# Weights and x stored tile by tile in DRAM, and the second piece of x loaded before the scale's rows

### What is the reference?

```
shift, scale, gate, shift2, scale2, gate2 = split(silu(c) @ ada_w + ada_b, 6)
h = layernorm(x) * (1 + scale) + shift
q, k, v = split(h @ qkv_w + qkv_b, 3)
x = x + gate * (softmax(q k^T / sqrt(32)) v @ proj_w + proj_b)
h = layernorm(x) * (1 + scale2) + shift2
x = x + gate2 * (gelu(h @ fc1_w + fc1_b) @ fc2_w + fc2_b)
```

### What was edited?

The host stores each weight as blocks of 512 columns (fc2_w: of 512 rows), each block with a partition's four rows side by side (8 KB), and x as eight pieces of 256 tokens with a partition's two rows side by side (4 KB). The loads move the same bytes to the same places. The two first pieces of x are now loaded before `ada[1]`. The orders of the opening on TensorE, ScalarE and VectorE are changed with it.

```diff
@@ sync
-                sp.dma_start(x_in[h % 2][:, :, :], x_v[:, 2 * h:2 * h + 2, :]).then_inc(x_loaded[h % 2], 16)
+                sp.dma_start(x_in[h % 2][:, :, :], ins["x"][h]).then_inc(x_loaded[h % 2], 16)
-                sp.dma_start(ada[n][:, :, :], ins["ada_w"][n].rearrange("(k p) n -> p k n", p=P)).then_inc(ada_loaded[n], 16)
+                sp.dma_start(ada[n][:, :, :], ins["ada_w"][n]).then_inc(ada_loaded[n], 16)
-                sp.dma_start(w_raw[0][:, half, :], ins["qkv_w"].rearrange("(k p) n -> p k n", p=P)[:, half, D:2 * D]).then_inc(wk_loaded[n], 16)
+                sp.dma_start(w_raw[0][:, half, :], ins["qkv_w"][0][:, half, :]).then_inc(wk_loaded[n], 16)
...
             load_x(0)
+            load_x(1)
             load_ada(1)
-            load_x(1)
             load_wk(0)
             load_wk(1)
             load_ada(0)
...
-                sp.dma_start(w1_raw[n][:, :, :], ins["fc1_w"].rearrange("(k p) n -> p k n", p=P)[:, :, n * D:(n + 1) * D]).then_inc(w1_loaded[n], 16)
+                sp.dma_start(w1_raw[n][:, :, :], ins["fc1_w"][n]).then_inc(w1_loaded[n], 16)
@@ tensor
-            keep_busy(27)
+            keep_busy(25)
             transposes(0)
             keep_busy(2)
             transposes(1)
+            keep_busy(8)
+            transposes(2)
+            keep_busy(2)
             pe.wait_ge(rep_done, KT)
-            keep_busy(4)
             early_ada(0, 1)
+            transposes(3)
             pe.wait_ge(pick_done, KT)
             early_columns(0)
-            transposes(2)
-            keep_busy(2)
-            transposes(3)
-            keep_busy(8)
+            keep_busy(4)
@@ scalar
             upper_h(0)
             upper_h(1)
+            upper_h(2)
             copy_part(0)
-            upper_h(2)
             upper_h(3)
@@ vector
             normalise(1)
+            x_stats(2)
             lower_h(0)
+            x_stats(3)
             lower_h(1)
-            x_stats(2)
-            x_stats(3)
             normalise(2)
             normalise(3)
+            lower_h(2)
+            lower_h(3)
             modulation_column(0, 1)
             modulation_scale(0)
-            lower_h(2)
-            lower_h(3)
@@ host
+    def blocks(a, n):
+        return np.ascontiguousarray(a.reshape(KT, P, n, D).transpose(2, 1, 0, 3))
+
+    shared["ada_w"] = blocks(w["ada_w"], NADA)
+    shared["qkv_w"] = blocks(w["qkv_w"], 3)[[1, 0, 2]]
+    shared["proj_w"] = blocks(w["proj_w"], 1)[0]
+    shared["fc1_w"] = blocks(w["fc1_w"], FT // KT)
+    shared["fc2_w"] = np.ascontiguousarray(w["fc2_w"].reshape(FT // KT, KT, P, D).transpose(0, 2, 1, 3))
```

More of the change, by code:

```diff
@@ L360, in add_pair @@
                                  ALU.add).then_inc(pool_pairs, 1)
-        x_v = ins["x"].rearrange("(t p) d -> p t d", p=P)
         out_v = out.rearrange("(t p) d -> p t d", p=P)
@@ L437, in _ @@
             for n in (1, 2):
-                at = (n - 1) * 2 * D
-                sp.dma_start(w_raw[n][:, :, :], ins["qkv_w"].rearrange("(k p) n -> p k n", p=P)[:, :, at:at + D]).then_inc(w_loaded[n], 16)
+                sp.dma_start(w_raw[n][:, :, :], ins["qkv_w"][n]).then_inc(w_loaded[n], 16)
             load_x(2)
@@ L494, in _ @@
             sp.wait_ge(s_full, HG * NKT * LAST)
-            sp.dma_start(wp_raw[:, :, :], ins["proj_w"].rearrange("(k p) n -> p k n", p=P)).then_inc(wp_loaded, 16)
+            sp.dma_start(wp_raw[:, :, :], ins["proj_w"]).then_inc(wp_loaded, 16)
             sp.dma_start(bp_bc[:, :], ins["proj_b"][None, :].to_broadcast([P, D])).then_inc(tail_loaded, 16)
-            sp.dma_start(xres[:, :, :], x_v[:, 0:TT, :]).then_inc(tail_loaded, 16)
+            sp.dma_start(xres[:, :, :].rearrange("p (h t) d -> p h (t d)", h=2), ins["x"][0:2].rearrange("h p t d -> p h (t d)")).then_inc(tail_loaded, 16)
             def load_w1(n):
-                sp.dma_start(w1_raw[n][:, :, :], ins["fc1_w"].rearrange("(k p) n -> p k n", p=P)[:, :, n * D:(n + 1) * D]).then_inc(w1_loaded[n], 16)
+                sp.dma_start(w1_raw[n][:, :, :], ins["fc1_w"][n]).then_inc(w1_loaded[n], 16)
             def load_w2(n):
-                sp.dma_start(w2_raw[n][:, :, :], ins["fc2_w"].rearrange("(f p) n -> p f n", p=P)[:, 4 * n:4 * n + 4, :]).then_inc(w2_loaded[n], 16)
+                sp.dma_start(w2_raw[n][:, :, :], ins["fc2_w"][n]).then_inc(w2_loaded[n], 16)
             load_w1(0)
@@ L1436 @@
     shared = {name: np.ascontiguousarray(w[name]) for name in _WHOLE}
-    shared["ada_w"] = np.ascontiguousarray(w["ada_w"].reshape(D, NADA, D).transpose(1, 0, 2))
+    def blocks(a, n):
[5 more added lines that the diff above has]
+    shared["fc2_w"] = np.ascontiguousarray(w["fc2_w"].reshape(FT // KT, KT, P, D).transpose(0, 2, 1, 3))
     maps = []
@@ L1444 @@
             **shared,
-            "x": np.ascontiguousarray(np.concatenate([x[b, at:], x[b, :at]])),
+            "x": np.ascontiguousarray(np.concatenate([x[b, at:], x[b, :at]]).reshape(NKT // 2, 2, P, D).transpose(0, 2, 1, 3)),
             "cols": np.ascontiguousarray(vectors.reshape(N_COLS, P).transpose(1, 0)),
```

### What did one profiled run look like?

The page is one execution under the profiler, slowest core; times in us unless marked ns, Lnnn a source line. Parts: engine busy times, 40 slices in busy tenths (PEclk is TensorE's granted clock), DMA queues, the critical chain, the costliest instruction groups (busy, mean ns, idle before and its releaser), DMA issues.

```text
span 489.5 us, 6767 instructions; the slowest of 8 cores (488.1 to 489.5 us)
## 1 busy us (share of the span) xinstructions
PE 474.3 (97%) x2534; PEld 308.8 (63%) x2534; DVE 311.5 (64%) x532; ACT 217.0 (44%) x387; POOL 160.5 (33%) x140
## 2 busy tenths in 40 slices
PE   8899999999999999999999999999999888999997
PEld 8677887787787545444544444543443687888885
DVE  4655568588667977667665866835950784645433
ACT  2444223223211656647655655667783475141210
POOL 1100000000000487667667568768790100000000
PEclk9899999999999999999999999999999979999999
DMA  7947798965044932333063200008103970000002
GB/s 190 306 174 217 220 286 219 288 196 146 23 150 87 189 72 66 65 68 65 2 148 69 65 2 16 9 1 273 31 1 119 239 265 1 0 0 1 0 2 86
DMA packets 26744, 53.31 MB, mean 109 GB/s; under 512 B 3336, under 2 KB 3400, under 8 KB 26712
## 3 DMA queue, kind: packets, MB, share of 16 engines
q1 hardware_dynamic: 26712, 52.88, 39.2%
HBM read 40.93 MB, written 11.03 MB: 106 GB/s over the span
## 4 chain that ended last, share of the span: by engine, by line
PE 85%; DVE 6%; DMA 3%; issue 3%; ACT 2%; POOL 0%; SPq 0%; POOLq 0%; ACTq 0%
PE bank L632 19%; PE bank L743 12%; PE bank L590 12%; PE bank L734 11%; PE bank L887 9%; PE bank L873 8%; PE bank L753 5%; DVE mpart L1144 3%; DMA x_in<-in_x 2%; PE bank L554 2%; PE bank L763 2%; ACT prob L1013 2%; PE bank L573 1%; PE bank L693 1%; PE bank L565 1%
## 5 line engine op out<-in xcount | busy, mean ns | idle before, releaser
L1144 DVE TENSOR_REDUCE mpart<-bank 128x1 f32<-128x512 f32 x256 | 160.6, 682 | 63.4 <-PE bank L590 63.0
L359 POOL TENSOR_TENSOR pair<-prob 128x512 f32<-128x512 f32 x112 | 148.3, 1353 | 99.0 <-ACT prob L1013 98.8
L1013 ACT ACTIVATE prob<-bank 128x512 f32<-128x512 f32 x256 | 132.6, 616 | 76.6 <-PE bank L734 75.5
L590 PE MATMUL bank<-ks,qs 96*128 96x512 f32 x256 | 107.7, 428 | 1.8 <-DVE mpart L1144 0.9
L734 PE MATMUL bank<-qs,ks 97*128 97x512 f32 x256 | 92.3, 408 | 1.6 <-ACT prob L1013 1.1
L590 PEld LDWEIGHTS bank<-ks,qs 96*128 96x128 f32 x256 | 47.7, 188 | 48.4 <-issue 21.1
L743 PE MATMUL bank<-prob,vs 128*32 128x512 f32 x512 | 62.2, 598 | 0.0
L734 PEld LDWEIGHTS bank<-qs,ks 97*128 97x128 f32 x256 | 47.6, 189 | 23.0 <-ACT prob L1013 13.5
L534 POOL TENSOR_TENSOR rstd<-var_eps,minus_half 128x1 f32<-128x1 f32 x20 | 11.5, 573 | 133.0 <-DVE var_eps L1093 133.0
L989 ACT ACTIVATE st<-bank,qkv_b 128x512 fp32r<-128x512 f32 x20 | 13.6, 688 | 44.8 <-PE bank L632 42.8
L743 PEld LDWEIGHTS bank<-prob,vs 128*32 128x32 f32 x512 | 13.8, 109 | 29.3 <-issue 16.5
(11 more groups left out here) (139 smaller groups left out, 649.0 us busy)
## 6 DMA issues: line engine op xcount, KB each, us to landing
ks<-k_dram SPq DMA_DIRECT2D x45, 256.0 KB, 6.3
w_raw<-in_fc_w SPq DMA_DIRECT2D x8, 1024.0 KB, 13.8
k_dram<-st SPq DMA_DIRECT2D x15, 512.0 KB, 5.4
ada<-in_ada_w SPq DMA_DIRECT2D x6, 1024.0 KB, 13.6
x_in<-in_x SPq DMA_DIRECT2D x8, 512.0 KB, 12.3
qs<-q_dram SPq DMA_DIRECT2D x12, 256.0 KB, 8.2
q_dram<-st SPq DMA_DIRECT2D x4, 512.0 KB, 6.9
wk_raw<-in_qkv_w SPq DMA_DIRECT2D x2, 512.0 KB, 12.4
```

Of the source, the lines that this page charges most:

```text
L359: engine.tensor_tensor(pair[pair_slot(s, p)][:, j, :], prob[2 * p % RING][:, j, :], prob[(2 * p + 1) % RING][:, j, :], ALU.add).then_inc(p ...
L590: nc.tensor.matmul(mx_ps[n % NBANK][:, :], qs[s % 3][0:STACK, j, q * P:(q + 1) * P], ks[s % 2][0:STACK, j, c * CH:(c + 1) * CH], start=Tru ...
L1013: nc.scalar.activation(prob[kt % RING][:, j, :], score_bank(HG * n + j)[:, :], ACT.Exp, scale=SCALE).then_inc(exp_done, 1)
L1144: nc.vector.tensor_reduce(mpart[:, jq, c:c + 1], mx_ps[n % NBANK][:, :], AX_X, ALU.max).then_inc(mx_free, 1)
```

### How long did it take before?

| | us |
|---|---|
| time, median of 3 runs (490.7 to 491.25) | 491.24 |
| the profiled execution's own time | 491.27 |
| its span (slowest core; the others 488.1 and up) | 489.5 |
| TensorE matmul busy | 474.3 (97%) |
| VectorE busy | 311.5 (64%) |
| ScalarE busy | 217.0 (44%) |
| DMA: 26,744 packets, 53.31 MB, mean | 109 GB/s |

### What happened to the run time?

New time over old: 1.0029, so close to no change.

| | before | after |
|---|---|---|
| time, median, us | 491.27 | 492.72 |
| ratio, 95% interval | | 1.0029 [1.0021, 1.0038] |
| lowest time, us | 490.45 | 492.14 |
| span of the profiled execution, slowest core, us | 489.5 | 490.3 |

The change costs 1.4 us.

A forecast was written before the change was run, and what follows sets the result against it. The prediction took TensorE to bound the stages the change touches most. The order alone gave about nothing and an earlier first piece of x 0.3 to 0.5 us: 491.2 - 0.4 is 490.8 us, range 489.0 to 492.8.

The forecast's parts named there:

- Transfers bound nothing after the opening: After the opening: TensorE waits for no transfer once its first real products run at 21.1 us; all other loads are hidden.
- The wait for the second piece of x goes: Opening, VectorE: x's second piece, placed ahead of the scale's rows, lands before 11.08 us, removing a wait of about 2.3 us.
- The new order gives about nothing: Opening: the reordered chain reaches the products at 21.0 us, against 21.1 in the old chain.
- third tile at 15.2: Opening: third normalised tile ready at 15.2 us, against 16.1 before, with two lower halves of 0.69 us between the statistics.
- scale at 19.7: Opening: the scale is done at 19.7 us, its product now standing behind the third tile's transposes and ending at 17.4.
- products at 21.0: Opening, TensorE: products can start at 21.0 us, after first quarters of the weights' two halves; 21.1 in the old chain.
- the sum: Opening: statistics and lower halves added from 11.08 us to the third tile at 15.2, then a chain to 21.0.
- the term for the first quarters of the weights: Opening, after the scale: first quarters of the weights' two halves, 0.64 and 0.69 us, from 19.7 to 21.0.
- 0.3 to 0.5 us remains from the first piece of x: Opening: if larger rows land x's first piece half a microsecond sooner, the run gains 0.3 to 0.5 us.
- A half-speed stretch may lie on the scale's chain or the first products: Opening, TensorE clock: with eight fillers moved ahead, a half-speed stretch there could cost 1.5 us, giving 492.7.
- the way to the other side: The clock, strongest way to a slower result, 492.7 us; slower by over 0.2% was given 0.32.
- The change acts through the opening alone: Whole kernel: larger rows in DRAM can shorten the run only through the opening; every other load counted as hidden.

### Why was the prediction wrong?

The prediction was 490.8 us, 0.4 faster; measured were 492.72 us, 1.4 slower. The main cause: with the new orders, TensorE's clock falls to half on some cores while it runs real products; in the kernel before it fell under fillers. In the traced execution four of eight cores have such a stretch, one at 20 us and three in the attention at 161 or 330 us, and they span 489.6 to 490.3 us; the other four span 487.9 to 488.7. The time is the slowest of eight cores, and each of the nine executions counted had a core over 489.95 us. The stretch at 20 us comes from the opening: the new order leaves TensorE waiting for 1.2 us right before the first key products, behind four fillers where the old order ran eight. What brings the later ones is open.

- *Transfers bound nothing after the opening; larger rows help only there.* The first half held: with the new layout and the old orders the kernel took 491.16 us, ratio 0.9991 [0.9979, 1.0003]. The Trainium skill (Perfetto Trace Analysis, DMA Optimizations) says that going from 2 KB to 4 or 8 KB can raise throughput much where a kernel is DMA-bound. Here a block of ada_w landed in 12.2 us after the change, against 13.6 and 12.7 in two traces of the kernel before, and the time of the layout alone did not move beyond the noise.
- *The wait for the second piece of x goes.* Right: the statistics of the third tile began at 10.7 us with no wait on the profiled core, instead of 13.4 on the profiled core before.
- *The new order gives about nothing: third tile at 15.2, scale at 19.7, products at 21.0, or half a microsecond less.* On the profiled core it was 14.6, 19.0 and 20.7, so the sum came out close partly by luck: the third tile was 0.6 us earlier than the sum has it, and the term for the first quarters of the weights, put at 1.3 us, took 1.8. The scale's product now stands behind the third tile's transposes, in one long chain. And the order did cost something: with the new layout in both, and the first statistics at 6.47 us in both, the mean first key product is at 19.99 us with the old orders and at 20.37 with the new.
- *0.3 to 0.5 us remains from the first piece of x.* Wrong. Its statistics started 0.36 us earlier in the mean of the cores, at 6.47 us. But the kernel before, at 6.83, had them at 6.68 when traced again and at 6.36 with fillers added, its loads unchanged, so a gain of this size is not shown. The 0.38 us that the new order costs would have taken it back: the key products start at 20.37 us after the change and at 20.34 before.
- *A half-speed stretch may lie on the scale's chain or the first products and cost 1.5 us: 492.7.* This was named as the way to the other side, and its first half is what happened on some cores. The step that failed is its weight: the prediction priced one stretch on one core and took the undisturbed core for the likeliest case. It did not ask how often one core of eight has it. Of the changed kernel's cores 22 of 72 spanned over 489.95 us, against 7 of 480 before. At 30% a core, an execution of eight cores without one would be the exception, by estimate about one in eighteen.
- *The change acts through the opening alone.* This failed too. Half-speed stretches in the attention, which the prediction does not name, were on three of the four slowed cores, the slowest (490.3 us) among them. That 492.7 meets the measured 492.72 is therefore luck in part.

What ties the first kind to the waits: with only the wait before the third tile filled (eight fillers made twelve) the kernel took 492.22 us, and three of eight traced cores fell to half speed at 20 us; these spanned 489.9 to 490.5 us, the other five 488.1 to 488.7. With the wait before the key products filled as well, none of the eight did, and it took 491.87 us, ratio 1.0008 [0.9999, 1.0017], and 6 of 80 cores spanned over 489.95 us instead of 21 of 88. The orders cost about 1.6 us against the layout alone, and filling both waits gave 0.85 of it back.

What each thing costs a core can be estimated from the eight traces, 64 cores, by a fit of their spans. A core whose first key product starts at 20.0 us, with none of what follows, spans 488.0 us. Each microsecond of later start adds 1.0, a stretch at 20 to 22 us adds 1.7, one at 161 or 330 us adds 1.2, and a stretch after 390 us of the long kind adds 0.7; the rest has a spread of 0.25 us. So the change lost by stretches on products and won back a little after 390 us, where the long kind was on five of eight traced cores before and on one after.

The rest is not settled. Half-speed stretches at pauses of the attention (at 161 and 329 to 333 us) were on 9 of 32 traced cores of the kernels with the new order and on none of 32 with the old, so they do come with the order. TensorE's pauses there are the same in both: from 324 us up to the stretch at 330 us it was busy for 5.5 of 6 us on core 0, before and after. That an earlier low stretch protects from them is refuted twice: the old kernel with its waits filled lost its early stretch and stayed at 491.05 us, and the changed kernel with a gap before 10 us had early stretches, and late ones too, at 494.2 us. That they depend on when each core's pauses come is my guess, and was not tested.

Why one core falls and its neighbour does not, under one program, fits the Trainium skill (TensorE: Matmul & The Clock Gate, the part on the HAM clock gate), by which activity is watched on a free-running beat that does not start with the kernel. By that rule the same wait costs on some cores and not on others. The traces agree, with three of eight cores slowed where all eight had the same 1.2 us wait; the beat itself they do not show.

### What carries over to other kernels?

When a wait of TensorE is moved or its fillers are taken away, look at what runs just behind it. A low clock under fillers costs little: with the layout alone, the five cores that had it at 16 us spanned 488.3 to 488.9 us and the three without it 487.8 to 487.9. A low clock on products cost a core about 1.7 us at the first key products and about 1.2 us in the attention, by estimate. For a time that is the slowest of eight cores, work out the chance for eight from the chance on one before calling the quiet case the likeliest, and read the spans of all cores, not the profiled one. Taking a wait for data out of a chain gives nothing if another chain, put in series by the same reordering, ends at the same instant. A single trace of the kernel before is a poor base for small gains: the mean start of its first statistics moved by 0.15 us from one trace of it to the next.

### What was not expected of the hardware?

- Short waits were enough to lower the clock: 1.2 us before the key products, with 0.2 us before the scale's column products, were followed by a granted clock of 0.59 in 20 to 23 us (core 0, only the wait before the third tile filled). Five other cores with the same 1.2 us were not slowed.
- The mean clock of a core is a poor guide to its span: before, 0.990 went with 488.1 to 489.5 us, after, 0.993 with 489.6 to 490.3. A low stretch under fillers or after 390 us counts in the mean as much as one on products.
- Six more fillers in the kernel before started its first key products 1.0 us earlier. About half of that, 0.47 us, is that x came earlier in this trace; the other 0.57 us goes with the fillers and transposes that no longer ran at half speed.
